# Turning the second mixture's weights inside the first mixture's blocks, setting up the second attention in the adding stage, and a new order of TensorE's work in the first attention

### Which function is being tuned?

```python
x = x + tanh(g_xattn[0]) * L0_xattn(ctx_1024, layernorm(x))   # 16 heads of 64, keys from context and latents
x = x + tanh(g_ffn[0])   * L0_ffn(layernorm(x))               # 8 experts, 128 -> 512 -> 128, gelu, top 2
x = x + tanh(g_xattn[1]) * L1_xattn(layernorm(x), ctx, ctx)   # 16 heads of 8
x = x + tanh(g_ffn[1])   * L1_ffn(layernorm(x))               # 8 experts, silu(x w1^T) * (x w3^T), then w2^T, top 2
```

### What was edited?

Three parts.

- The stage that turned the second mixture's weights is gone. A class, SecondWeights, is passed as a guest to the first mixture's blocks: the three loads are issued by SyncE at blocks 4, 8 and 12; at blocks 4 to 15 TensorE turns four chunks each at the end of its step into the one PSUM bank that was free, ScalarE copies them out at the end of its own step and issues the store after each fourth quad; the router is turned at block 64.
- The first mixture's adding runs in the same program blocks as the setup of the second attention. SyncE issues the pair loads, ScalarE issues the setup's loads, GpSimd clears buffers first and then adds pairs, VectorE does the setup on the weights first, then adds and takes statistics, then the layer norm factors.
- In a unit of the first attention the split products on the values and the projection come after the extra transposes and the routing work.

```diff
@@ first attention, TensorE, in a unit (after the transposes of the probabilities)
-                ga, ua = unit_before(g, u, 3)
-                ja = j if u >= 3 else 1 - j
-                if exists(ga, NG):
-                    pe.wait_ge(probsT_lo_ready, UN * ga + ua + 1)
...
-                    split_product(p_attended[:], rows_hi[ja][:, ua % GB, :], rows_lo[ja][:, ua % GB, :],
-                                  probsT_hi[ua % 2][:], probsT_lo[ua % 2][:]).then_inc(attended_made, 1)
                 before = round_of((v - 1) % 4, m if v else m - 1)
                 if u == 0 and exists(before, routing.ROUNDS):
...
                     last.then_inc(proj_turned, 1)
-                gp, r = projected_by(g, u)
-                if exists(gp, NG):
-                    project(gp, r)
                 if routed and u == 7 and v != 1:
...
                     routing.turn(pe, h, 1)
+                ga, ua = unit_before(g, u, 3)
+                ja = j if u >= 3 else 1 - j
+                if exists(ga, NG):
+                    pe.wait_ge(probsT_lo_ready, UN * ga + ua + 1)
...
+                    split_product(p_attended[:], rows_hi[ja][:, ua % GB, :], rows_lo[ja][:, ua % GB, :],
+                                  probsT_hi[ua % 2][:], probsT_lo[ua % 2][:]).then_inc(attended_made, 1)
+                gp, r = projected_by(g, u)
+                if exists(gp, NG):
+                    project(gp, r)
@@ the guest of the first mixture's blocks (expert_scratch_1 is removed)
+class SecondWeights:
+    QUADS = E1 * (I1 // P) // 4
+    LOAD_AT, TURN_AT = (4, 8, 12), 4
...
+    def on_sync(self, sp, b):
+        if b in self.LOAD_AT:
+            i = self.LOAD_AT.index(b)
+            raw = ...
+            sp.dma_start(raw, self.sources[i]).then_inc(self.weights_in[i], 16)
+            if i == 2:
+                sp.dma_start(self.raw_router[:], self.gate1).then_inc(self.router_in, 16)
+
+    def on_tensor(self, pe, b):
+        n = b - self.TURN_AT
+        if 0 <= n < 3 * self.QUADS:
+            i, q = divmod(n, self.QUADS)
+            if q == 0:
+                pe.wait_ge(self.weights_in[i], 16)
+            if n:
+                pe.wait_ge(self.taken, n)
+            for c in range(4):
+                last = self.nc.tensor.transpose(self.bank[:, c, :], self.raw[i][:, 4 * q + c, :], self.ident[:])
+            last.then_inc(self.turned, 1)
...
+    def on_scalar(self, act, b):
+        n = b - self.TURN_AT
+        if 0 <= n < 3 * self.QUADS:
+            i, q = divmod(n, self.QUADS)
+            act.wait_ge(self.turned, n + 1)
+            self.nc.scalar.copy(self.turned_sb[i][:, 4 * q:4 * q + 4, :], self.bank[:]).then_inc(self.taken, 1)
+            if q == self.QUADS - 1:
+                act.wait_ge(self.taken, n + 1)
+                act.dma_start(self.scratch.rearrange("(e p) m -> p e m", e=E1)[:, :, i * I1:(i + 1) * I1],
+                              self.turned_sb[i][:].rearrange("p (e c) m -> p e (c m)", e=E1)).then_inc(self.loaded, 16)
@@ setup of the second attention, now with the adding of the first mixture
+        add_on_sync, add_on_pool, add_on_vector, _ = combine_parts(nc, setup, new_sem, "m0", pairs_dram, x_sb, stats, None)
         @block.sync
-            for dst, src in loads:
-                sp.dma_start(dst[:], src).then_inc(weights_in, 16)
+            add_on_sync(sp)
         @block.gpsimd
...
+            pool.wait_ge(cleared, 6)
+            add_on_pool(pool)
         @block.scalar
+            for dst, src in loads:
+                act.dma_start(dst[:], src).then_inc(weights_in, 16)
             factors_scalar(act)
         @block.vector
-            factors_vector(vec)
-            nc.vector.scalar_tensor_tensor(recentre[:], mean, -1.0, rstd, ALU.mult, ALU.mult)
...
             nc.vector.tensor_tensor(b_out[:], p_bias, b_out[:], ALU.add)
+            add_on_vector(vec)
+            factors_vector(vec)
+            nc.vector.scalar_tensor_tensor(recentre[:], mean, -1.0, rstd, ALU.mult, ALU.mult)
```

More of the change, by code:

```diff
@@ L639, in build @@
                         gate0, gate0_b, consts, consts_on_pool, tables)
+        router_1 = sb("m1_router", [P, E1])
         with stage_semaphores(nc) as stage_sem, ExitStack() as inner:
[L641 to L644, removed]
+            weights_1 = SecondWeights(nc, inner, stage_sem, w1_1, w3_1, w2_1, gate1, ident, router_1)
+            expert_blocks(nc, inner, stage_sem, "m0", False, scratch_0, rows_dram, pairs_dram, tables, consts["slot_id"], ident, scratch_landed, b2_0, weights_1)
         with stage_semaphores(nc) as stage_sem, ExitStack() as inner:
             attention_1(nc, inner, stage_sem, wq1, bq1, wk1, bk1, wv1, bv1, wo1, bo1,
-                        x_sb, ctx_sb, ident, gates, stats, mean, rstd, tmp, router_1, consts, rows_dram, tables)
-        experts_1(nc, sem, scratch_1, consts, tables, rows_dram, pairs_dram, x_sb, ident, stats, out)
+                        x_sb, ctx_sb, ident, gates, stats, mean, rstd, tmp, router_1, consts, rows_dram, tables, pairs_dram)
+        experts_1(nc, sem, weights_1.scratch, consts, tables, rows_dram, pairs_dram, x_sb, ident, stats, out)
 def attention_0(nc, stack, new_sem, x, ctx_in, g_xattn, g_ffn, ln1_g, ln1_b, ln2_g, ln2_b, wq0, wkv0, wo0,
@@ L1040, in steps @@
                     routing.turn(pe, h, 1)
+                ga, ua = unit_before(g, u, 3)
+                ja = j if u >= 3 else 1 - j
+                if exists(ga, NG):
+                    pe.wait_ge(probsT_lo_ready, UN * ga + ua + 1)
+                    if ua == 0:
+                        pe.wait_ge(rows_lo_ready, ga + 1)
+                    if exists(ga - 1, NG) or ua >= 1:
+                        pe.wait_ge(attended_lo_ready, UN * ga + ua)
+                    split_product(p_attended[:], rows_hi[ja][:, ua % GB, :], rows_lo[ja][:, ua % GB, :],
[3 more added lines that the diff above has]
+                    project(gp, r)
         over_groups(pe, steps)
@@ L1278, in expert_scratch_0 @@
     return scratch, landed, on_sync, on_pool
[L1281 to L1339, removed]
@@ L1390, in routing_constants, with __init__, on_vector_at_end, on_scalar_at_end @@
     return names, on_pool
-def expert_blocks(nc, stack, new_sem, tag, gated, weights_dram, rows_dram, out_dram, tables, slot_id, ident, scratch_landed, bias_dram):
+class SecondWeights:
+    QUADS = E1 * (I1 // P) // 4
+    LOAD_AT, TURN_AT = (4, 8, 12), 4
+    def __init__(self, nc, stack, new_sem, w1_1, w3_1, w2_1, gate1, ident, router):
+        self.nc, self.ident, self.router = nc, ident, router
+        chunks = I1 // P
+        self.scratch = nc.dram_tensor("m1_weights_dram", (E1 * P, 3 * I1), F32, kind="Internal").ap()
+        self.raw = [stack.enter_context(nc.sbuf_tensor(f"m1_raw{i}", [P, E1 * chunks, P], F32)) for i in range(3)]
+        self.turned_sb = [stack.enter_context(nc.sbuf_tensor(f"m1_turned{i}", [P, E1 * chunks, P], F32)) for i in range(3)]
+        self.raw_router = stack.enter_context(nc.sbuf_tensor("m1_raw_router", [E1, P], F32))
+        self.bank = stack.enter_context(nc.psum_tensor("m1_bank", [P, 4, P], F32))
+        self.sources = [w1_1.rearrange("e (c p) h -> p e c h", p=P), w3_1.rearrange("e (c p) h -> p e c h", p=P), w2_1.rearrange("e h i -> h e i")]
+        self.gate1 = gate1
+        self.weights_in = [new_sem(f"m1_in{i}") for i in range(3)]
+        self.router_in, self.turned, self.taken, self.loaded = (new_sem("m1_" + n) for n in ("router_in", "turned", "taken", "loaded"))
+        self.router_turned = new_sem("m1_router_turned")
+    def on_sync(self, sp, b):
+        if b in self.LOAD_AT:
+            i = self.LOAD_AT.index(b)
+            raw = self.raw[i][:].rearrange("p (e c) h -> p e c h", e=E1) if i < 2 else self.raw[i][:].rearrange("p (e c) i -> p e (c i)", e=E1)
+            sp.dma_start(raw, self.sources[i]).then_inc(self.weights_in[i], 16)
[12 more added lines that the diff above has]
+            last.then_inc(self.turned, 1)
+        if b == NB // 8 * 8:
+            pe.wait_ge(self.router_in, 16)
+            pe.wait_ge(self.taken, 3 * self.QUADS)
+            self.nc.tensor.transpose(self.bank[:, 0, 0:E1], self.raw_router[:], self.ident[0:E1, 0:E1]).then_inc(self.router_turned, 1)
+    def on_scalar(self, act, b):
[8 more added lines that the diff above has]
+                              self.turned_sb[i][:].rearrange("p (e c) m -> p e (c m)", e=E1)).then_inc(self.loaded, 16)
+    def on_vector_at_end(self, vec):
+        vec.wait_ge(self.router_turned, 1)
+        self.nc.vector.tensor_copy(self.router[:], self.bank[:, 0, 0:E1])
+    def on_scalar_at_end(self, act):
+        act.wait_ge(self.loaded, 48)
@@ L1399, in expert_blocks @@
+def expert_blocks(nc, stack, new_sem, tag, gated, weights_dram, rows_dram, out_dram, tables, slot_id, ident, scratch_landed, bias_dram, guest):
     width = weights_dram.shape[1]
@@ L1475, in steps @@
                 sp.dma_start(weights[i][:], weights_dram[bass.ds(whose, P), :]).then_inc(weights_in[i], 16)
```

(51 more changed lines are left out.)

### What did one profiled run look like?

How to read it: one execution, slowest core, us unless ns; L and a number is a source line. 1 busy time by engine, 2 the same in 40 slices (tenths; PEclk the granted TensorE clock), 3 DMA queues, 4 the chain that set the end, 5 groups by cost and what they waited for, 6 DMA issues and landing times. The chain is left out here.

```text
span 2195.0 us, 47797 instructions
## 1 busy us (share of the span) xinstructions
PE 1847.5 (84%) x14121; PEld 1699.7 (77%) x14121; DVE 1430.1 (65%) x3575; ACT 1519.9 (69%) x4582; POOL 1119.1 (51%) x1258
## 2 busy tenths in 40 slices
PE   2699999999999999999169998169999999639990
PEld 2599999999999999998069998147777777539990
DVE  3677778788787878787334443447777777537772
ACT  1488888888787878887058886157776776427770
POOL 2233334546363545545646555434366666647774
PEclk9699999999999999999589999579999999769995
DMA  9999910000000000000167774900000000148877
GB/s 198 174 169 163 163 30 8 15 6 17 2 20 4 17 6 12 10 10 12 33 216 229 228 228 125 247 28 1 1 21 21 20 20 21 35 124 256 251 231 232
DMA packets 197923, 197.72 MB, mean 90 GB/s; under 512 B 17887, under 2 KB 168822, under 8 KB 197569
## 3 DMA queue, kind: packets, MB, share of 16 engines
q1 hardware_dynamic: 163264, 152.72, 29.9%
q0 software_dynamic: 17664, 33.88, 4.6%
q10 hardware_dynamic: 16768, 8.39, 1.7%
HBM read 119.68 MB, written 81.28 MB: 92 GB/s over the span
## 5 line engine op out<-in xcount | busy, mean ns | idle before, releaser
L1218 POOL TENSOR_TENSOR a_probs<-a_exps,a_rsums 128x512 f32<-128x512 f32 x256 | 266.5, 1041 | 405.2 <-DVE a_rsums L1116 399.2
L1089 ACT ACTIVATE a_exps<-a_p_scores,a_negmax 128x128 f32<-128x128 f32 x1024 | 364.8, 378 | 1.8 <-DVE a_negmax L1120 1.8
L420 POOL DMA_INDIRECT rows_dram<-a_r_payload,a_r_slots x256 | 256.9, 1003 | 80.5 <-issue 55.4
L974 PE MATMUL a_p_scores<-a_kvT,a_queries 128*128 128x128 f32 x2048 | 273.1, 277 | 0.0
L974 PEld LDWEIGHTS a_p_scores<-a_kvT,a_queries 128*128 128x128 f32 x2048 | 254.0, 193 | 0.0
L1125 DVE TENSOR_TENSOR a_probsT_lo<-a_p_probsT,a_probsT_hi 128x512 fp32r<-128x512 f32 x256 | 177.2, 692 | 77.0 <-ACT a_probsT_hi L1074 75.5
L2035 POOL TENSOR_TENSOR a_key_heads<-a_keys,a_head_mask 128x512 f32<-128x512 f32 x128 | 133.1, 1040 | 182.7 <-PE a_p_scores L1843 170.1
L1089 ACT ACTIVATION_READ_ACCUMULATOR a_exps<-a_p_scores,a_negmax 128x1 f32 x1024 | 221.1, 216 | 0.0
L1120 DVE TENSOR_REDUCE a_negmax<-a_p_scores 128x4 f32<-128x512 f32 x256 | 174.8, 683 | 57.5 <-PE a_p_scores L974 51.8
L1074 ACT CAST a_probsT_hi<-a_p_probsT 128x512 fp32r<-128x512 f32 x256 | 151.4, 591 | 82.2 <-PE a_p_probsT L983 81.5
L1618 POOL DMA_INDIRECT pairs_dram<-m0x_result,m0x_targets x142 | 146.8, 1034 | 118.1 <-ACT m0x_result L1567 63.6
(11 more groups left out here) (322 smaller groups left out, 5664.6 us busy)
## 6 DMA issues: line engine op xcount, KB each, us to landing
m0x_weights<-m_weights_dram SPq DMA_DIRECT2D x71, 514.0 KB
rows_dram<-a_blank SPq DMA_DIRECT2D x64, 520.0 KB, 11.7
m1x_weights<-m_weights_dram SPq DMA_DIRECT2D x71, 384.0 KB
m0x_rows<-rows_dram SPq DMA_DIRECT2D x71, 130.0 KB
m1x_rows<-rows_dram SPq DMA_DIRECT2D x71, 130.0 KB
m0c_pairs<-pairs_dram SPq DMA_DIRECT2D x32, 256.0 KB, 4.9
m1c_pairs<-pairs_dram SPq DMA_DIRECT2D x32, 256.0 KB, 6.1
ctx_sb<-in_ctx_dram ACTq DMA_DIRECT2D x8, 512.0 KB
```

Of the source, the lines that this page charges most:

```text
L420: pool.indirect_dma_start(out=self.rows_dram, out_offset=bass.IndirectOffsetOnAxis(ap=self.slots(h)[:, t, k:k + 1], axis=0), in_=self.payl ...
L974: last = nc.tensor.matmul(p_scores[u % 2][:, i, :], queries[:, 4 * half + i, b, :, :], kvT[j][:, b, :, :], start=True, stop=True)
L1089: last = nc.scalar.activation(exps[u % 2][:, i, :], p_scores[u % 2][:, i, :], ACT.Exp, bias=negmax[u % 2][:, i:i + 1], accum_out=sums[u % ...
L1218: nc.gpsimd.tensor_tensor(probs[us % 2][:], exps[us % 2][:], rsums[us % 2][:].unsqueeze(2).broadcast_to([P, 4, P]), ALU.mult).then_inc(pro ...
```

### What were the times without the change?

| what | value |
|---|---|
| time, median of 3 (lowest to highest) | 2190.86 us (2190.12 to 2193.24) |
| the profiled execution's own time | 2196.78 us, span 2195.0 us |
| mean granted clock of TensorE in the profile | 0.921 of full speed |
| busy share TensorE / VectorE / ScalarE / GpSimd | 84% / 65% / 69% / 51% |
| DMA | 197.72 MB, mean 90 GB/s |

### What was expected?

The prediction took TensorE to bound the first mixture's blocks and first attention, and to be almost idle in the gap between additions and second attention. Its terms: 2190.9 - 22 + 9 = 2178 us, range 2167 to 2188 us.

### What happened to the run time?

Faster: a run takes 0.75% less time than it did.

| | before | after |
|---|---|---|
| time, median (lowest to highest) of six runs | 2194.19 us (2190.12 to 2201.64) | 2179.97 us (2173.36 to 2184.49) |
| ratio, 95% interval | | 0.9925 (0.9911 to 0.9939) |
| profiled execution, its own time and span | 2196.78 us, 2195.0 us | 2180.93 us, 2179.0 us |
| mean granted clock of TensorE | 0.921 | 0.926 |

A forecast was written before the change was run, and what follows sets the result against it.

The forecast's parts named there:

- 22 us returned at the gap: Between the first mixture's last addition and the second attention: of 31.8 us, all but 4.3 and 5 us return, about 22 us.
- 4.3 us for the layer norm's factors: In the second attention's setup: only the layer norm's factors, about 4.3 us, must still follow the additions.
- 5 us for a later start of the additions: In the joined stage: additions start later behind the setup's loads, clears and weight work, about 5 us by estimate.
- 9 us lost in the blocks: In the first mixture's blocks: turning the second mixture's weights there costs about 9 us, for transposes and waits.
- The 5 us for twelve times four transposes: In the first mixture's blocks: four transposes cost 0.43 us, twelve quads about 5 us.
- The 4 us for late transfers: In the first mixture's blocks: about 6.3 MB more traffic makes blocks wait another 4 us for weights or a raw load.
- Nothing from the new order, plus or minus 4 us: In the first attention: the new order of TensorE's work moves no time, zero plus or minus 4 us.
- The way to a slower end: First attention's 256 units each stall TensorE 0.07 us, 18 us, and DMA collisions cost 10 us more than counted: 2206 us.
- 10 us more than counted: Part of the way to a slower end: DMA collisions cost 10 us more than counted.

### Why was the prediction right, and where it was off?

The prediction was 2178 us (2167 to 2188 us); 2179.97 us were measured. The main cause of the gain is that the second mixture's weights are no longer turned in a stage of their own. With this part alone the kernel took 2175.26 us, ratio 0.9909 (0.9893 to 0.9925); the time from the last scatter of the first mixture to the second attention's first work fell from 72.1 us to 49.6 us, and the blocks paid 6.1 us of it.

That the time came out within 2 us is in part luck: from the profiles the blocks lost 3 us less than forecast and the new order returned 5.3 us that were not counted, while stretches that the change doesn't touch came out 5 us longer; and the forecast started from the median of three runs, 2190.9 us, where six gave 2194.19 us. Its fall was 13 us; the medians fell by 14.2 us.

- **22 us returned at the gap** between the last addition and the second attention. 21.8 us were measured. The reason was only half right: the forecast counted on 4.3 us for the layer norm's factors behind the additions and 5 us for a later start of the additions being all that remains, and 3.6 us and 5.9 us (11.0 - 5.1) did remain, with 0.7 us more ahead of the stage. But that sum, 10.2 us, is what adding and setup cost apart (9.4 us from the last addition's statistics to the second attention in the kernel with the turning alone). So the joining returned nothing: taken apart again, the same stretch took 50.5 us beside 50.3 us. The forecast didn't ask that part for a price of its own.
- **9 us lost in the blocks.** 6.1 us were measured. The 5 us for twelve times four transposes held: 3.88 us a block instead of 3.44 us, 5.3 us. The 4 us for late transfers were mis-sized: one block waited, 0.8 us, though the DMA engines ran at 308 GB/s and a share of 0.94. The ring of eight blocks was far enough ahead of the rest. The router's 0.36 us was missing.
- **Nothing from the new order, plus or minus 4 us.** This is the step that failed in its mechanism. Within a unit it held: four transposes still cost some 0.45 us. But the forecast took TensorE to work without a gap in the first attention; its rows came from inside a turn of the loop, and the order also decides what stands last ahead of the loop's return. Before, that was sixteen short products of the logits; TensorE idled 1.6 to 2.1 us at each of three returns and its clock fell to 1.2 GHz. With the split products last, it idled about 1.0 us and the clock stayed at 2.4 GHz: 9.2 us saved at the three returns, and 6.2 us and 7.9 us against two other kernels with the old order. The other units gave back 4.0 us of that; in one of them TensorE waits 0.61 us for the input of transposes that now come earlier in its order. No term of the forecast had either. The new order alone took 2189.54 us, ratio 0.9981 (0.9972 to 0.9991), some 4 us; with only the logits put back to the end the scores of the first attention spanned 938.2 us instead of 929.5 us.
- **The way to a slower end** (every unit stalls by 0.07 us) didn't come about, where 18 us were feared: a unit without transposes lasts 3.42 us as it lasted 3.44 us, and all units away from the returns together lost the 4.0 us just named. Late transfers cost 0.8 us, not 10 us more than counted.
- **What stays open.** The parts don't add up in the times. The order gave 4 us alone and about 3 us of the scores' span in the profiles (929.0 to 930.0 us in four kernels with it, 931.3 to 934.8 us in three without), but with the turning and the joined stage in place undoing it left 2179.49 us, ratio 0.9926 beside 0.9925, and the kernel with the turning and the new order, adding and setup apart, was slower (0.9938, 0.9924 to 0.9952) than with the turning alone (0.9909, 0.9893 to 0.9925). Runs of one kernel spread by 4 to 12 us here. One source of it shows in the profiles: the second attention, which no part touches, spanned between 427.3 and 432.9 us from its first to its last scores in the eight kernels, with its clock's falls at different places. So the joining's and the order's worth beside the turning are not settled to better than some 5 us.

The Trainium skill's page "TensorE: Matmul & The Clock Gate", section "What's actually happening", says that the clock has two states and that the engine's recent activity sets them; the granted clock of 0.89 to 0.94 around the returns before, and of 1.00 after, agrees.

### What carries over to other kernels?

A setup stage that leaves the bounding engine idle is worth moving between the blocks of a stage that this engine bounds, if its own work there is small: 5.3 us of transposes, 6.1 us in the blocks in all, bought 22 us here. Before joining two stages, sum what must still stand ahead and behind in the joined one: here it was as long as the two apart. And when work within a loop is put in another order, look at what stands last ahead of the loop's return, not only at the units inside it.

### What was not expected of the hardware?

- At the returns of the loop TensorE waits for nothing that the profile names ("issue"), 0.94 to 2.10 us in the kernels here. In the four kernels whose turn ends on the sixteen short products it was 1.50 to 2.10 us, and the clock fell at eleven of twelve returns; in the four that end on the split products it was 0.94 to 1.48 us, and the clock fell at none of twelve. What in the return takes the time was not shown.
- GpSimd's and VectorE's additions in SBUF delay each other, and it is the one that starts second that takes longer. In the kernel after, VectorE's first addition, at 1386.76 us, took 0.68 us alone; its second began at 1388.27 us, while GpSimd's was running (1387.59 to 1388.85 us), and took 1.13 us; so did the thirteen that followed it, and the last, alone again, took 0.67 us. In the kernel before GpSimd started second, at 1392.87 us beside VectorE's addition from 1392.53 us on: VectorE's took 0.69 us, and GpSimd's 1.47 us instead of 1.26 us. The Trainium skill's page "SBUF — State Buffer", section "SBUF: two separate sides", says that the two share a port pair that the first to start holds for its whole instruction; 0.45 us of delay for 0.58 us of overlap agrees roughly.
- An issue on SyncE's queue behind a 1 MB load took 3.21 us instead of 0.34 us, and 4.56 us behind the second, so a large load held up small ones that had nothing to do with it. Behind the third, with the router's load of 0.89 us in between, it took 0.37 us.
